# DLRM tower: two-source comparisons, five layer-1 steps, another order of tiles, and the vectors kept by vector and then sample

## The diff under test

- A picked table's comparison is `scalar_tensor_tensor` with a column of ones as second tensor, where it was `tensor_scalar`. ScalarE makes one or two of the eight one-hot parts of a table, where it made one. The low part of a table is subtracted in quarters between the comparisons. The tables have five buffers, where they had eight.
- `xt` is laid out `[D, vector, sample]` for all 512 samples, where it was `[D, sample, vector]` for one tile. Looked-up vectors are copied there straight from PSUM (`found` is gone), with five of them held twice. A product uses 32 stationary rows, where it used 29, and reads its operands one element from each vector.
- `zt` has five steps, where it had six, and holds all four tiles; the dense rows are loaded once. Steps 0 to 2 take pairs of earlier vectors, steps 3 and 4 those of later ones.
- The order of the tiles on TensorE is written out: products of tiles 0 and 1, layers of tile 0, products of tile 2, layers of tile 1, layers of tile 2, and for tile 3 first the products of 19 vectors and three steps of layer 1, then the products of the other eight and two steps.
- Layer 2 has samples as output rows and a bias matmul before it; layer 3 is one VectorE instruction that takes the maximum with zero, multiplies by w3 and sums.
- ScalarE's and VectorE's loops over tiles are unrolled, and the blocks of transposes are 2, 4, 4, 4 and 4 vectors, copied to `xt` by ScalarE (even blocks) and VectorE (odd blocks).

```diff
-        xt = sb("xt", [D, P, QUAD])
-        zt = sb("zt", [P, STEPS, P])
+        xt = sb("xt", [D, SLOTS, B])
+        zt = sb("zt", [P, STEPS, TILES, P])
...
-                    made = dve.tensor_scalar(hot[:, k % 2, c, :], ids_all[:, k, :],
-                                             row_no[:, c:c + 1], None, ALU.is_equal)
+                    made = dve.scalar_tensor_tensor(hot[:, k % 2, c, :], ids_all[:, k, :], row_no[:, c:c + 1],
+                                                    ones[:, 0:1].to_broadcast([P, B]), ALU.is_equal, ALU.mult)
...
+                    if c >= HALF:
+                        low_quarter(k, n)
+                        n += 1
...
+        def z_early(copy, t, samples):
+            for q in range(GROUP):
+                n, v = height(q, True), EARLY_COLS - 1 + EARLY * q
+                for s in samples:
+                    last = copy(
+                        zt[QUAD * q:QUAD * q + n, 0:EARLY, t, QUAD * s:QUAD * (s + 1)],
+                        gram[QUAD * s:QUAD * s + n, :, v:v + EARLY].rearrange("p g j -> p j g"))
+            return last
...
+        def z_copies(eng, copy, t, samples, main_done, done):
+            eng.wait_ge(s_gram, t + 1)
+            z_early(copy, t, samples).then_inc(main_done, 1)
+            if t < LAST:
+                z_late(copy, t, samples, 0, GROUPS)
+            eng.wait_ge(main_done, t + 1)
+            z_lows(copy, t, samples).then_inc(done, 1)
...
-                        last = pe.matmul(
-                            gram[QUAD * s:QUAD * s + LOW_ROWS, f, g * COLS:(g + 1) * COLS],
-                            xt[:, b, 0:LOW_ROWS], xt[:, b, 1:VECS], start=True, stop=True,
-                            tile_position=(0, QUAD * s))
+                        b = P * t + QUAD * s + g
+                        last = pe.matmul(gram[QUAD * s:QUAD * s + rows_used, g, v0 - 1:v1 - 1],
+                                         xt[:, 0:rows_used, b],
+                                         xt[:, DUPS + v0:DUPS + v1, b], start=True, stop=True,
+                                         tile_position=(0, QUAD * s))
...
+                    pe.matmul(ps2[:, :], ones[0:1, :], b2_sb[:, :], start=True, stop=False)
+                pe.wait_ge(s_h1, C1 * t + j + 1)
+                last = pe.matmul(ps2[:, :], h1[:, j, :], w2_sb[:, j, :], start=False, stop=j == C1 - 1)
...
+            every = range(STEPS)
+            for k in range(3):
+                transposes(1, k)
+            all_products(0)
+            transposes(1, 3)
+            transposes(1, 4)
+            all_products(1)
...
+            transposes(2, 0)
+            transposes(2, 1)
+            layers(0, every)
+            for k in range(2, NB):
+                transposes(2, k)
+            all_products(2)
+            layers(1, every)
+            transposes(3, 0)
+            transposes(3, 1)
+            z_done(LAST)
+            layers(2, every)
+            transposes(3, 2)
+
+            blocks_in_xt(LAST, range(EARLY_BLOCKS))
+            products(LAST, range(GROUPS), EARLY_ROWS, (1, LATE_COLS))
+            transposes(LAST, 3)
+            z_done(TILES)
+            for c in range(C1):
+                layer1(LAST, c, range(EARLY))
+            transposes(LAST, 4)
+            blocks_in_xt(LAST, range(EARLY_BLOCKS, NB))
+            for f in range(2):
+                products(LAST, range(GROUPS // 2 * f, GROUPS // 2 * (f + 1)), QUAD, (LATE_COLS, VECS))
+            z_done(TILES + 2)
+            layers(LAST, range(EARLY, STEPS))
```

More of the change, by code:

```diff
@@ L24, with height @@
 PADDED = P * ROWS_EACH
-PARTS = 2
 HALF = ROWS_EACH // 2
-BY_DVE = ROWS_EACH - 1
+QUARTERS = 4
+K = len(PICKED)
+BUFFERS = 5
+BY_ACT = [2, 1, 2, 1, 2, 1, 2, 1]
+BY_DVE = [ROWS_EACH - n for n in BY_ACT]
+SQUARES = [sum(BY_ACT[:k]) for k in range(K + 1)]
 GATHERED = [f for f in range(FIELDS) if f not in PICKED]
-K = len(PICKED)
 ORDER = [FIELDS] + PICKED + GATHERED
 AHEAD = K + 1
[L35 to L40, removed]
+DUPS = QUAD - (VECS - 1)
+SLOTS = DUPS + VECS
+COLS = VECS - 1
 GROUP = P // QUAD
 GROUPS = P // GROUP
[L46 to L62, removed]
+STEPS, EARLY = 5, 3
+LATE = STEPS - EARLY
+EARLY_COLS = VECS - GROUP * STEPS
+LATE_COLS = EARLY_COLS + GROUP * EARLY
+LOWS = [(3, 1), (2, 1 + EARLY)]
+def height(q, early):
+    return DUPS + (EARLY_COLS + EARLY * (q + 1) - 1 if early else LATE_COLS + LATE * (q + 1) - 1)
+SPARES = [(0, height(0, True), 17, 3), (1, height(1, True), 14, 3), (2, height(2, True), 11, 3), (3, height(3, True), 1, 2)]
+BLOCKS = [[9, 10], [11, 12, 13, 14], [15, 16, 17, 18], [19, 20, 21, 22], [23, 24, 25, 26]]
+NB = len(BLOCKS)
+TP = 3
+FIRST = ([("lookup", 0), ("lookup", 1), ("block", 0), ("block", 1), ("lookup", 2), ("block", 2), ("lookup", 3),
+          ("block", 3), ("lookup", 4), ("block", 4)] + [("lookup", k) for k in range(5, K)])
+BEFORE = 2
+LAST = TILES - 1
+EARLY_BLOCKS = 3
+EARLY_ROWS = height(GROUP - 1, True)
 WARM = 10
-TP = 3
 N1, N2 = 512, 256
-C1, C2 = N1 // P, N2 // P
+C1 = N1 // P
 def build(nc, x_t, ids, picked_ids, picked_tables, tables, w1, b1, w2, b2, w3, out):
@@ L163, in build, with place @@
         gathers = [16 * len(blk) for blk in BLOCKS]
+        def place(t, k):
+            n = NB * t + k
+            return n % TP, n // TP + 1
         def xt_block(eng, copy, t, k):
             blk = BLOCKS[k]
[L168 to L180, removed]
+            i, n = place(t, k)
+            eng.wait_ge(s_tr[i], n)
+            copy(xt[:, DUPS + blk[0]:DUPS + blk[-1] + 1, P * t:P * (t + 1)], tp[:, i, 0:len(blk), :]).then_inc(s_xt[i], 1)
@@ new lines, in z_lows @@
+        def z_lows(copy, t, samples):
+            for q, v in LOWS:
+                for s in samples:
+                    last = copy(
+                        zt[QUAD * q:QUAD * q + DUPS, 0:EARLY, t, QUAD * s:QUAD * (s + 1)],
+                        gram[QUAD * s:QUAD * s + DUPS, :, v - 1:v - 1 + EARLY].rearrange("p g j -> p j g"))
+            return last
+        def z_copies(eng, copy, t, samples, main_done, done):
[5 more added lines that the diff above has]
+            z_lows(copy, t, samples).then_inc(done, 1)
@@ L207, in _, with z_rest @@
+        def z_rest(eng, copy, samples, done):
+            for f in range(2):
+                eng.wait_ge(s_gram, TILES + f + 1)
+                z_late(copy, LAST, samples, GROUPS // 2 * f, GROUPS // 2 * (f + 1)).then_inc(done, 1)
         @block.sync
         def _(sp):
-            sp.dma_start(idx[:, :, :], ids_v).then_inc(s_idx, 16)
[L210 to L214, removed]
@@ new lines, in _ @@
+            table_load(0)
+            for k in range(1, BUFFERS):
+                ids_load(k)
+                table_load(k)
+            sp.dma_start(xs[:, :], x_t).then_inc(s_dense, 16)
+            for k in range(BUFFERS, K):
+                ids_load(k)
+            for to, small in ((w3_sb, w3.to_broadcast([P, N2])), (b1_sb, b1), (b2_sb, b2)):
+                sp.dma_start(to[:, :], small).then_inc(s_small, 16)
+            for k in range(BUFFERS, K):
+                table_load(k)
+            sp.wait_ge(s_pad, 1)
@@ new lines, in _ @@
+            n = 0
+            for q, r, rows_each, js in SPARES:
+                m = rows_each * js
+                sp.dma_start(zt[QUAD * q + r:QUAD * q + r + rows_each, 0:js, :, :].rearrange("i j t b -> i j (t b)"),
+                             x_t[n:n + m].rearrange("(i j) b -> i j b", j=js)).then_inc(s_spare, 16)
+                n += m
+            for j in range(STEPS):
+                sp.dma_start(w1_sb[:, j, :], w1[:, j, :]).then_inc(s_w1, 16)
+            sp.dma_start(w2_sb[:, :, :], w2.rearrange("(c p) n -> p c n", p=P)).then_inc(s_w2, 16)
@@ L319, in hidden, with low_quarter, table @@
                     act.activation(h1[:, c, :], chunk(c), ACT.Relu, bias=b1_sb[:, c:c + 1]).then_inc(s_h1, 1)
-                act.wait_ge(s_l2, t + 1)
-                for c in range(C2):
-                    act.activation(h2[:, c, :], ps2[:, c, :], ACT.Relu, bias=b2_sb[:, c:c + 1]).then_inc(s_h2, 1)
-            def results(t):
-                act.wait_ge(s_l3, t + 1)
-                copy(y_sb[:, bass.ds(t, 1)], ps2[:, C2, 0:1]).then_inc(s_y, 1)
-            z_fills(0)
-            with act.Fori(0, TILES - 1) as t:
-                ahead(t + 1)
-                hidden(t)
-                z_fills(t + 1)
-                results(t)
-            hidden(TILES - 1)
-            results(TILES - 1)
+            xt_block(act, copy, 1, 0)
+            xt_block(act, copy, 1, 2)
+            z_copies(act, copy, 0, (0, 1), s_main_a, s_za)
+            xt_block(act, copy, 1, 4)
+            z_copies(act, copy, 1, (0, 1), s_main_a, s_za)
+            xt_block(act, copy, 2, 0)
+            relus(0)
+            xt_block(act, copy, 2, 2)
+            xt_block(act, copy, 2, 4)
+            z_copies(act, copy, 2, (0, 1), s_main_a, s_za)
+            relus(1)
+            xt_block(act, copy, 3, 0)
+            relus(2)
+            xt_block(act, copy, 3, 2)
```

(162 more changed lines are left out.)

239 lines of the change are left out of this document (96 added, 143 removed).

## The computation

```python
# 512 samples, 26 tables of 128-wide rows; 8 tables have 1000 rows (PICKED), 18 are larger (GATHERED)
e = stack([tbl_f[ids[:, f]] for f in range(26)], axis=1)            # 512 x 26 x 128
combined = concatenate([e, r_dense_x[:, None, :]], axis=1)          # 27 vectors per sample
interact = einsum('bfd,bgd->bfg', combined, combined)
z = interact[:, I, J]                                               # the 351 pairs with I < J
h = concatenate([z, r_dense_x], axis=1)                             # 479
h = maximum(h @ W_top1 + b_top1, 0)                                 # 512
h = maximum(h @ W_top2 + b_top2, 0)                                 # 256
y = h @ W_top3                                                      # 1
```

## The kernel as it stood

| what | value |
|---|---|
| median of three runs | 134.54 us (132.73 to 135.37) |
| the profiled execution's own time | 133.75 us |
| its span | 131.9 us |
| mean granted TensorE clock | 0.871 |
| TensorE matmul busy | 102.8 us (78%) |
| ScalarE / VectorE busy | 71.6 us / 65.7 us |
| GpSimd busy | 80.7 us |
| chain that ended last | GpSimd 53%, TensorE 18%, issue 15%, DMA 7%, VectorE 4% |
| products of the samples (L416) | first starts at 50.6 us, last at 115.9 us |
| last gather issued | starts at 105.3 us |

### Profiler output for the unedited kernel

How to read it: one execution, slowest core, us unless ns; L and a number is a source line. 1 busy time by engine, 2 the same in 40 slices (tenths; PEclk the granted TensorE clock), 3 DMA queues, 4 the chain that set the end, 5 groups by cost and what they waited for, 6 DMA issues and landing times.

```text
span 131.9 us, 3645 instructions
## 1 busy us (share of the span) xinstructions
PE 102.8 (78%) x1516; PEld 89.5 (68%) x1516; DVE 65.7 (50%) x160; ACT 71.6 (54%) x163; POOL 80.7 (61%) x80
## 2 busy tenths in 40 slices
PE   4989999204999997349998858999655999447991
PEld 4857777104788886339996738997545999447981
DVE  1499999970039910895030796021599011791000
ACT  3495669820138793899121799213599323792222
POOL 2498898887788887777778778778777720000000
PEclk9999999955589999997799985699995599955999
DMA  3999999982121102212213212113122110000000
GB/s 67 315 409 396 384 388 288 356 295 62 46 60 42 40 22 63 60 46 60 67 40 84 58 48 60 47 52 79 52 60 63 41 40 6 21 5 0 5 0 1
DMA packets 7539, 13.94 MB, mean 106 GB/s; under 512 B 2364, under 2 KB 3428, under 8 KB 7524
## 3 DMA queue, kind: packets, MB, share of 16 engines
q1 hardware_dynamic: 5076, 8.73, 19.4%
q0 software_dynamic: 2304, 4.72, 13.3%
q10 hardware_dynamic: 144, 0.26, 0.8%
HBM read 13.71 MB, written 0.00 MB: 104 GB/s over the span
## 4 chain that ended last, share of the span: by engine, by line
POOL 53%; PE 18%; issue 15%; DMA 7%; DVE 4%; POOLq 1%; ACT 1%; DVEq 0%
POOL rows L248 53%; PE hid L425 11%; DMA rows<-tbl,idx 4%; DVE zt L185 3%; PE ps L434 3%; DMA idx<-ids 3%; PE tp L408 2%; PE gram L416 1%; POOLq L71 1%; DVE zt L177 1%; ACT h L322 0%; PE ps L443 0%; DVEq L71 0%; ACT y_sb L256 0%; POOLq L245 0%
## 5 line engine op out<-in xcount | busy, mean ns | idle before, releaser
L248 POOL DMA_INDIRECT rows<-tbl,idx x72 | 79.8, 1108 | 24.8 <-issue 21.3
L425 PE MATMUL hid<-zt,w_sb 128*128 128x128 f32 x192 | 30.6, 328 | 5.2 <-DVE zt L185 5.2
L395 PE MATMUL hid<-hot,part 128*128 128x512 f32 x128 | 33.5, 420 | 0.8 <-ACT part L256 0.8
L425 PEld LDWEIGHTS hid<-zt,w_sb 128*128 128x128 f32 x192 | 29.5, 242 | 5.9 <-issue 5.9
L395 PEld LDWEIGHTS hid<-hot,part 128*128 128x128 f32 x128 | 24.9, 201 | 7.8 <-ACT part L256 1.1
L256 ACT ACTIVATE zt<-gram 26x96 f32<-26x96 f32 (+1 forms) x80 | 24.5, 307 | 10.2 <-PE gram L416 9.2
L349 DVE TENSOR_SCALAR hot<-ids_all,row_no 128x512 fp32r<-128x512 int32 x56 | 22.9, 480 | 13.9 <-PE hid L395 9.7
L416 PE MATMUL gram<-xt 128*29 128x26 f32 x1024 | 15.8, 194 | 7.6 <-issue 5.8
L185 DVE COPY zt<-gram 26x96 f32<-26x96 f32 x64 | 21.0, 328 | 1.0
L408 PE MATMUL tp<-ident,rows 128*128 128x128 f32 x72 | 12.1, 301 | 11.0 <-DMA rows<-tbl,idx 10.9
L416 PEld LDWEIGHTS gram<-xt 128*29 128x29 f32 x1024 | 12.7, 107 | 11.0 <-issue 9.9
(11 more groups left out here) (19 smaller groups left out, 29.2 us busy)
## 6 DMA issues: line engine op xcount, KB each, us to landing
tbl<-picked_tables SPq DMA_DIRECT2D x8, 512.0 KB, 8.1
ids_all<-picked_ids SPq DMA_DIRECT2D x7, 256.0 KB, 8.1
w_sb<-w SPq DMA_DIRECT2D x6, 256.0 KB, 7.6
rows<-tbl,idx POOLq DMA_INDIRECT x72, 2.5
w_sb<-w SPq DMA_DIRECT2D x1, 512.0 KB, 11.0
ids_all<-picked_ids ACTq DMA_DIRECT2D x1, 256.0 KB, 4.4
found<-x_t SPq DMA_DIRECT2D x1, 256.0 KB, 14.3
zt<-x_t SPq DMA_DIRECT2D x12, 18.0 KB
```

The source lines that it names most:

```text
L248: pool.indirect_dma_start(rows[:, t % 2, p - AHEAD, :], None, tables[f][:, :], bass.IndirectOffsetOnAxis(ap=idx[:, t, f:f + 1], axis=0),). ...
L395: last = pe.matmul(lookup_bank(k), part[:, i, n, c, :], hot[:, i, c, :], start=n == 0 and c == 0, stop=n == PARTS - 1 and c == ROWS_EACH - 1)
L425: last = pe.matmul(chunk(c), w1_sb[:, j, c * P:(c + 1) * P], zt[:, j, :], start=j == 0, stop=j == STEPS - 1)
```

## Expected

The prediction took lookups up to 50.6 us, then TensorE's own work, as the bound. From 134.5 us it took 8 and 4 off and gave 5 back: 127.5, stated as 127 us, range 120.5 to 134.

## Measured

Change in run time: +14.5%.

The changed kernel took 153.25 us (median of four, 152.42 to 153.78) beside 134.33 us for the kernel before: 1.145 times as long, 95% interval 1.133 to 1.157. It is 19 us slower.

The account below looks back on a forecast made before the run.

Parts of the forecast that it names:

- The operands are now read one element every 2048 bytes: Products of four tiles: if strided reads make each half as long again, 11 us lost, 138 us; slower had chance 0.14.
- Tile 3 does its first 19 vectors and three layer-1 steps before the last gathers: End of kernel: 6.4 us of copies shrink to some 2; with the output as one VectorE instruction, about 4 us less.
- VectorE had 9.74 us of slack there, I let the products still begin near 50.6 us: Table lookups: VectorE's work rises from 4.1 to 5.2 us per table, its idle time absorbs this, first product not delayed.
- From there TensorE's own work sets the time: Behind the lookups, from 50.6 us: 76 us of TensorE work plus 5.2 waiting for copies reach the span of 131.9.
- Five steps instead of six: Layer 1 on TensorE: one step fewer takes 1.3 us off each tile, part of 8.0 us less in four tiles.
- Layer 3 off TensorE: Output layer: its 0.7 us per tile leaves TensorE, part of 8.0 us less in four tiles.
- The wait for the copies of tile 0: Products of tile 1 wait for copies out of the PSUM shared with tile 0: about 6.4 less 1 us given back.

## Looking back

### Why the prediction was wrong

The prediction was 127 us, range 120.5 to 134, and faster at 0.69. It came out at 153.25, slower by 19 us. Three separate causes make up the loss, shown by undoing each alone in the changed kernel: the strided reads of the products 8.8 us (144.4 us without), which is the largest, the split of the last tile 7.5 us (145.8 us without), and the two-source comparison 5.0 us (148.2 us without). With all three undone the kernel took 133.7 us against 134.5 for the kernel before. (The undone kernels ran in two later sessions than the 153.25 us; the kernel before took 134.2 and 134.5 us there, and 134.3 beside the changed one.) Runs of one kernel spread by up to 5.8 us, so each single price is good to two or three us: by the fastest run of each kernel they are 8.6, 8.1 and 6.7 us, by the spans of the profiled runs 10.0, 7.9 and 5.6. Together they account for the whole loss, and what is left of the change is worth nothing that can be measured.

- **"The operands are now read one element every 2048 bytes" was named, but as the unlikely other side, and put at nothing in the sum.** This is the step with the largest price. Beside the sum it was sized as half again for each product, 11 us in four tiles; it doubled their busy time. A tile's 256 pieces took 7.0 us in one go, 27 ns each, where 163 pieces in a row took 2.67 us, 16 ns each, when they read other elements that lie side by side. The busy time of the products went from 16.7 to 32.5 us by the stride alone. In time it cost 8.8 us and not the 16: once the pieces are short, TensorE waits on issue for 8.8 us inside the products, where it waited 0.6. With the stride (512 bytes there) put alone into the kernel before, that took 145.2 us (141.5 to 147.3) for 134.2. The Trainium skill ("SBUF — State Buffer", section "Door 1: The DMA port swizzle (why `[64,N]` ≈ `[32,N]`)") says that SBUF is read in lines of 16 bytes and that each access to a new line pays a penalty, which makes a stride free only up to four float32. The traces agree as far as they go: strides of 512 and 2048 bytes cost, and no read stride between 4 and 512 bytes was measured.

- **"Tile 3 does its first 19 vectors and three layer-1 steps before the last gathers" failed outright.** The last gather starts at 104.8 us, and TensorE comes to tile 3 at 115.4, so all rows are there and nothing is left to hide behind. The last gather's start, 105.3 us in the kernel before, and the start of tile 3's products there, 111.2 us, said so ahead. The forecast took 4 us off the end; the last tile went from 20.7 to 36.6 us. Of these 15.9 us the split is 7.4, by the trace with the tile left whole (29.2 us): it brings a second round of products, of copies and of waiting for them. The 24 layer-1 pieces behind its first wait (2.88 us) took 5.46 us at a granted clock of 0.50, the lower level of 1.2 GHz; in the stretch of the tile before them it was 0.97.

  The other 8.5 us are in that trace against the kernel before: 2.7 us of transposes and copies ahead of the products (in the kernel before they lay between the layers of the tile before), 2.2 us more of products, 2.0 us more of waiting for copies (the kernel before copied one half while it multiplied the other), and 1.6 us in the layers, of which a part is TensorE's clock: 20 pieces of layer 1 took 4.61 us behind a wait of 5.4 us, and 2.40 us in tile 0, where no wait came before them; the granted clock over the layers of the last tile was 0.68, between its two levels of 1.2 and 2.4 GHz, where it was 0.88 in the kernel before.

- **"VectorE had 9.74 us of slack there, I let the products still begin near 50.6 us" failed, by its size.** A comparison takes 0.68 us where it took 0.41. VectorE needs 5.7 us for a table and not the 5.2 that were estimated, where it needed 3.9. Over eight tables that is 14 us, more than the slack of 9.74 could take in. VectorE became the bound, and the first product moved from 50.6 to 56.25 us; with the one-source comparison alone put back it started at 50.7.

- **"From there TensorE's own work sets the time" left out the gathers and, in the last tile, what no longer overlaps.** The chain that ended last in the kernel before was 53% GpSimd: behind 50.6 us it goes mostly through the gathers, until a block of rows of tile 3 has landed at 100.4 us. The forecast's sum reached the span without the 3.4 us in which TensorE waited for rows there, since the busy times of groups overlap: they add up to 109.4 us where TensorE was busy for 102.8. With the three causes undone, the middle became 5.0 us shorter, although TensorE waited 6.4 us for rows where it had waited 3.4. But the last tile took 24.7 us for 20.7, also without a split, stride or slow comparison: 2.7 us of transposes and copies now stand ahead of its products, and it waits 2.0 us longer for the copies behind them. In sum that is 1 us, and no more of the forecast's gain came. The chain of the kernel before:

```profile
96.55 0.94 POOL rows L248
97.80 2.55 DMA rows<-tbl,idx
100.39 1.12 PE tp L408 x4
101.50 4.57 PE hid L425 x24
```

- **Five steps instead of six: right, as busy time.** Layer 1 was forecast to fall by 5.2 us in four tiles and fell by 5.0 (30.6 to 25.6).

- **Layer 3 off TensorE: right, but paid for elsewhere.** The 2.8 us are gone. The bias matmul takes 3.3 us and layer 2 12.6 where it took 10.0, which the sum left out (2.8 and 10.4 us with the three causes undone).

- **The wait for the copies of tile 0: right.** About 5.4 us were forecast; TensorE waited 5.2 us, or 5.43 us by the weight load. The forecast had 5 us given back in sum; the last tile's own copies, which no longer overlap its products, come on top.

```profile
69.46 7.12 PEld L458 LDWEIGHTS gram<-xt 128*32 128x32 f32 x256 [5.43 <-DVE xt L178]
69.49 7.20 PE L458 MATMUL gram<-xt 128*32 128x26 f32 x256 [5.23 <-DVE xt L178]
```

The releaser named here, a copy from the transposes, stands in VectorE's queue behind the copies of tile 0 to `zt`; it is these that TensorE waits for.

What stays open: whether the three causes interact at all, since their single prices add up to only 1.7 us more than the joint one, less than the spread of the runs; how the price of the stride divides between the stationary and the moving operand; and what each of the other parts of the change is worth. None of these was tried.

### What to carry to other kernels

Before a layout change, go through every reader and every writer of the tensor and price each at its own step: here the new layout made copies cheap (596 ns for 1163) and 512 samples' small matmuls twice as long. Before you take an engine's saved work off the time, look which engine the chain that ended last goes through: a part of the work saved on another one comes back as waiting, 3.0 us here. Work that is split so that a part can run ahead of a transfer gains only if the engine gets there before the transfer ends; compare those two times in the trace first, since each part brings its own wait for copies. Slack in one place of an engine's queue is spent once: multiply a longer instruction by its count over the whole stage before you set it against the slack.

### What the runs showed of the hardware

Copies slowed down while TensorE read with a stride. Timeline of the changed kernel, then of the kernel whose products read side by side:

```profile
56.02 1.98 DVE L178 COPY xt<-tp 128x512 f32<-128x512 f32 x1 [4.16 <-PE tp L441]
```

```profile
56.12 0.69 DVE L178 COPY xt<-tp 128x512 f32<-128x512 f32 x1 [4.18 <-PE tp L441]
```

The same copy beside the same products takes 1.98 us with strided reads and 0.69 us without, and ScalarE's takes 2.13 us for 0.60. So strided reads cost the engines that write at the same time as well. The written tensor need not be the one that is read: a copy from the lookups to `found` that ends beside the products takes 0.62 us in the kernel before, at 50.28 us, and 4.37 us in that kernel with the strided home:

```profile
49.11 4.37 ACT L256 ACTIVATE found<-hid 128x512 f32<-128x512 f32 x1
```

GpSimd's gathers take 0.94 us with VectorE idle, 1.02 us beside the two-source comparisons of the changed kernel, 1.28 us beside the one-source ones of the kernel before, and up to 2.36 us beside the changed kernel's subtractions of the low part. Two gathers of the changed kernel, the second beside three subtractions:

```profile
43.01 1.02 POOL L275 DMA_INDIRECT rows<-tbl,idx  x1 [0.30 <-issue]
...
44.34 2.36 POOL L275 DMA_INDIRECT rows<-tbl,idx  x1 [0.30 <-issue]
```

The Trainium skill ("GPSIMD Engine Reference", section "Key points") says that GpSimd shares its SBUF interfaces with VectorE and is held up by VectorE instructions in a 2-port mode or with two SBUF inputs. The subtractions, with two inputs in SBUF, agree; of the comparisons the ones with two tensors held the gathers up the least, 1.02 us, with a second tensor of one repeated column. In which mode the one-source comparison runs no view shows. Over all 72 gathers it came to nothing: 79.0 us busy after the change, 79.8 before, and 76.8 with the one-source comparison alone put back.
